# Self-attention, value and output projections in one block, with denominators of two heads inverted as 128x512

**Profile.** One profiled execution on the slowest core, in us unless ns is written; L12 is line 12 of the kernel. 1 busy time (PEld: TensorE's weight loads), 2 busy tenths in 40 slices (PEclk: granted clock), 3 DMA queues, 4 the chain that ended last, 5 costly groups with the idle time before them and its releaser, 6 DMA issues. The chain is left out here.

```text
span 1894.0 us, 24636 instructions; the slowest of 8 cores (1880.4 to 1894.0 us)
## 1 busy us (share of the span) xinstructions
PE 1721.4 (91%) x9270; PEld 1018.3 (54%) x9270; DVE 1190.3 (63%) x1286; ACT 978.8 (52%) x1565; POOL 837.4 (44%) x398
## 2 busy tenths in 40 slices
PE   4999879999999999999999999996979983599999
PEld 2788667774333333333333333334856763378887
DVE  4576624444777677777777777725437745677776
ACT  2234223334666666666666666673315531266675
POOL 0000000004989988999999999971016611000000
PEclk9999989999999999999999999998989996699999
DMA  5699987557654445454544445311733405069995
GB/s 168 224 282 293 301 199 215 178 167 173 140 111 92 94 104 122 105 122 105 122 105 97 96 102 123 86 42 45 259 92 104 131 1 200 6 208 333 337 332 196
DMA packets 171098, 294.15 MB, mean 155 GB/s; under 512 B 14114, under 2 KB 92578, under 8 KB 157602
## 3 DMA queue, kind: packets, MB, share of 16 engines
q1 hardware_dynamic: 170980, 292.58, 54.9%
HBM read 231.37 MB, written 61.16 MB: 154 GB/s over the span
## 5 line engine op out<-in xcount | busy, mean ns | idle before, releaser
L697 DVE CUSTOM_DVE_ANT_0 ps<-ps,xa_bias 128x2048 f32<-128x2048 f32 x256 | 588.7, 2300 | 280.8 <-PE ps L515 280.8
L685 POOL TENSOR_TENSOR xa_sums<-xa_p,xa_sums 128x1024 f32<-128x1024 f32 x294 | 699.0, 2378 | 77.0 <-ACT xa_p L664 40.7
L664 ACT ACTIVATE xa_p<-ps 128x512 f32<-128x512 f32 x1024 | 543.4, 598 | 265.3 <-PE ps L558 261.1
L574 PE MATMUL ps<-xa_p,xa_v 128*32 128x512 f32 x2048 | 377.3, 612 | 0.0
L576 PE MATMUL ps<-xa_p,xa_ones 128*32 128x512 f32 x704 | 372.9, 612 | 0.0
L558 PE MATMUL ps<-xa_q,xa_k 98*128 98x512 f32 x1024 | 347.9, 439 | 1.0 <-ACT xa_q L634 0.7
L558 PEld LDWEIGHTS ps<-xa_q,xa_k 98*128 98x128 f32 x1024 | 167.8, 189 | 266.3 <-ACT xa_p L664 221.3
L685 POOL TENSOR_TENSOR xa_sums<-xa_p 128x1024 f32<-128x1024 f32 x16 | 38.2, 2386 | 451.2 <-ACT xa_p L664 451.1
L515 PE MATMUL ps<-xa_km,xa_qm 32*128 32x512 f32 x1024 | 130.4, 498 | 23.5 <-DVE xa_mx L697 23.5
L595 PE MATMUL ps<-w_wv_hi,xa_k 128*128 128x512 f32 x512 | 132.8, 402 | 20.0 <-DVE xa_k L714 20.0
L1489 DVE TENSOR_TENSOR ex_w_lo<-m_parts,ex_w_hi 128x2048 fp32r<-128x2048 f32 x64 | 146.0, 2282 | 2.2 <-ACT ex_w_hi L1462 2.2
(11 more groups left out here) (201 smaller groups left out, 2309.0 us busy)
## 6 DMA issues: line engine op xcount, KB each, us to landing
m_parts<-in_w_gate_up SPq DMA_DIRECT2D x64, 1024.0 KB, 7.6
xa_k<-scr_k SPq DMA_DIRECT2D x192, 256.0 KB
c_raw<-in_ctx SPq DMA_DIRECT2D x32, 1024.0 KB, 11.7
xa_km<-scr_k SPq DMA_DIRECT2D x64, 256.0 KB, 5.8
scr_v<-xa_p SPq DMA_DIRECT2D x16, 1024.0 KB, 5.7
xa_v<-scr_v SPq DMA_DIRECT2D x32, 512.0 KB, 8.7
scr_k<-proj_khi SPq DMA_DIRECT2D x15, 1024.0 KB, 10.0
scr_k<-proj_klo SPq DMA_DIRECT2D x15, 1024.0 KB, 13.0
```

The source lines that it names most:

```text
L574: nc.tensor.matmul(g["ps"][j * XD:(j + 1) * XD, O, :], m["v"][:, n % 2, tile, :], weights(n, tile), start=(group == 0), stop=(tile + 3 >= ...
L664: nc.scalar.activation(m["p"][:, pair % RING, tile % 2 * BANK:(tile % 2 + 1) * BANK], g["ps"][:, SCORES + slot_of["score", n, tile] % SBAN ...
L685: nc.gpsimd.tensor_tensor(mine, m["p"][:, pair % RING, :], mine if i > 1 else m["p"][:, (n * PAIRS + on_pool[n][0]) % RING, :], ALU.add).t ...
L697: nc.vector.tensor_tensor_reduce(out=products, in0=products, in1=m["bias"][:, c].rearrange("p r x -> p (r x)"), scale=1.0, scalar=-3.0e38, ...
```

**Timings so far.**

| what | value |
|---|---|
| median of 3 runs | 1898.29 us (1893.63 to 1919.15) |
| the profiled execution | 1895.74 us, its span 1894.0 us |
| span of the 8 cores | 1880.4 to 1894.0 us |
| PE busy | 1721.4 us (91%) |
| DVE busy | 1190.3 us (63%) |
| ACT busy | 978.8 us (52%) |
| POOL busy | 837.4 us (44%) |

**Reference program.**

```python
q = (x @ Wq).reshape(b, s, H, DH)      # x normalised by rows; s = 512, 16 heads of 64
k = (x @ Wk).reshape(b, s, H, DH)
v = (x @ Wv).reshape(b, s, H, DH)
scores = jnp.einsum('bqhd,bkhd->bhqk', q, k) * SCALE
attn = jax.nn.softmax(scores, axis=-1)
out = jnp.einsum('bhqk,bkhd->bqhd', attn, v).reshape(b, s, H * DH)
return out @ Wo + bo                   # added to x
```

**Change tried.** The value projection moves from `self_projections` into the block of the attention, at its start and between the parts of head 0, and ScalarE, not VectorE, reads its results. The values of a head lie in a stationary operand of 128 columns: 64 of values, and 64 of ones (zeros in the low part), in an order that alternates with the head. The product so gives outputs by feature for 64 partitions, and 64 equal rows of sums for the other 64. ScalarE copies both into SBUF, two heads to a tile of 128x512, and VectorE inverts the sums of a pair as 128x512, in two halves of 128x256, one in each step, then multiplies and subtracts the rounded part once for each pair. The outputs now lie as the output projection wants them, so that neither turn is made. ScalarE and GpSimd split Wo in steps 3 to 10. The maxima are turned without the separate change of sign, since the row of ones is now -1. The output projection comes at the end of the same block, over chunks of features: six of eight chunks for two row groups before the values of the last head, the others after it.

```diff
-    VOUT = ROWS * SH * SD // BANK
+    VOUT = 0
...
-def self_attention(nc, g, ins, scr, v, out, early):
+def self_attention(nc, g, ins, scr, v, x_hi, x_lo, wv_hi, wv_lo, outs_hi, outs_lo, w_hi, w_lo, raw, bias, early):
+    KW = SH * SD // P
+    VOUT = ROWS * SH * SD // BANK
+    PAIRS = SH // 2
+    Y = [6, 7, 0, 1]
+    PER = QB + 1
+    KEPT = 3
+    HALF = S // 2
+    WFIRST = 3
...
+        def outputs_at(n):
+            return slice(n % 2 * SD, (n % 2 + 1) * SD)
+        def sums_at(n):
+            return slice((1 - n % 2) * SD, (2 - n % 2) * SD)
...
+            def values_lo(n):
+                pool.wait_ge(s["head_hi"], n + 1)
+                nc.gpsimd.tensor_tensor(m["v_lo"][:, n % BUFS, :, outputs_at(n)], v[:, :, n],
+                                        m["v_hi"][:, n % BUFS, :, outputs_at(n)].bitcast(F32), ALU.subtract).then_inc(s["head_lo"], 1)
+            for buf in range(BUFS):
+                nc.gpsimd.memset(words(m["v_hi"][:, buf, :, sums_at(buf)]), 1.0)
+                nc.gpsimd.memset(words(m["v_lo"][:, buf, :, sums_at(buf)]), 0.0)
...
+            for n in range(SH):
+                low_part(n)
+                if n + 2 < SH:
+                    values_lo(n + 2)
+                if WFIRST <= n < WFIRST + KW:
+                    pool.wait_ge(s["w_hi"], n - WFIRST + 1)
+                    nc.gpsimd.tensor_tensor(w_lo[:, n - WFIRST], raw(n - WFIRST), w_hi[:, n - WFIRST].bitcast(F32), ALU.subtract
+                                            ).then_inc(s["w_lo"], 1)
+                if n == SH - ROWS:
+                    pool.wait_ge(s["early"], 16 * len(early))
+                if SH - ROWS <= n:
+                    nc.gpsimd.tensor_tensor(g["x"][:, n - SH + ROWS, :], g["x"][:, n - SH + ROWS, :], bias, ALU.add).then_inc(s["biased"], 1)
...
+            def project_values(n):
+                bank = n if n < QB else O
+                if n > QB:
+                    pe.wait_ge(s["vread"], n)
+                count = 0
+                for x, weights in ((x_hi, wv_hi), (x_lo, wv_hi), (x_hi, wv_lo)):
+                    for k in range(KT):
+                        last = nc.tensor.matmul(g["ps"][:, bank, :], x[:, k, n % QB * P:(n % QB + 1) * P],
+                                                weights[:, k, n // QB * BANK:(n // QB + 1) * BANK], start=(count == 0), stop=(count == 3 * KT - 1))
+                        count += 1
+                last.then_inc(s["vprod"], 1)
...
+            def values(n, t):
+                if t == 0:
+                    pe.wait_ge(s["head_lo"], n + 1)
+                    if n >= 1:
+                        pe.wait_ge(s["kept"], 2 * n)
+                    else:
+                        pe.wait_ge(s["vread"], VOUT)
                 pe.wait_ge(s["low_pool" if t else "low_dve"], n + 1)
                 for c in range(2):
                     for i, (part, vp) in enumerate(((m["hi"], m["v_hi"]), (m["hi"], m["v_lo"]), (m["lo"], m["v_hi"]))):
+                        last = nc.tensor.matmul(g["ps"][:, O, :], vp[:, n % BUFS, 2 * t + c, :],
+                                                part[:, n % 2 * NG + t, c * BANK:(c + 1) * BANK],
                                                 start=(t == 0 and c == 0 and i == 0), stop=(t == NG - 1 and c == 1 and i == 2))
                 last.then_inc(s["pv"], 1)
...
+            def project_outputs(t, chunks):
+                for k in chunks:
+                    for i, (part, weights) in enumerate(((outs_hi, w_hi), (outs_lo, w_hi), (outs_hi, w_lo))):
+                        last = nc.tensor.matmul(g["ps"][:, Y[t], :], part[:, k, t * P:(t + 1) * P], weights[:, k, :],
+                                                start=(k == 0 and i == 0), stop=(k == KW - 1 and i == 2))
+                if KW - 1 in chunks:
+                    last.then_inc(s["prod"], 1)
+            project_values(0)
+            project_values(1)
+            for qb in range(QB - 1):
+                max_product(0, qb)
+            project_values(2)
+            max_product(0, QB - 1)
+            project_values(3)
+            turn_maxima(0)
+            project_values(4)
+            for n in range(SH):
+                scores(n, 0)
+                if n + 1 < SH:
                     for qb in range(QB - 1):
+                        max_product(n + 1, qb)
+                if n > 0:
+                    values(n - 1, 0)
+                else:
+                    project_values(5)
+                if n + 1 < SH:
+                    max_product(n + 1, QB - 1)
+                scores(n, 1)
+                if n == 0:
+                    project_values(6)
+                if n + 1 < SH:
+                    turn_maxima(n + 1)
+                if n > 0:
+                    values(n - 1, 1)
+                else:
+                    project_values(7)
+            pe.wait_ge(s["w_lo"], KW)
+            pe.wait_ge(s["o_lo"], PAIRS - 2)
+            pe.wait_ge(s["ring_out"], SH * PER)
+            for t in (0, 1):
+                project_outputs(t, range(0, KW - 2))
             for t in range(NG):
+                values(SH - 1, t)
+            pe.wait_ge(s["p"], SH * NG)
+            for t in (2, 3):
+                project_outputs(t, range(0, KW - 2))
+            pe.wait_ge(s["o_lo"], PAIRS - 1)
+            for t in range(ROWS):
+                project_outputs(t, [KW - 2])
+            pe.wait_ge(s["o_lo"], PAIRS)
+            for t in range(ROWS):
+                project_outputs(t, [KW - 1])
...
+            def values_hi(n):
...
+                nc.scalar.copy(m["v_hi"][:, n % BUFS, :, outputs_at(n)], v[:, :, n]).then_inc(s["head_hi"], 1)
...
+            def keep_outputs(n):
+                pair, at = n // 2, outputs_at(n)
+                act.wait_ge(s["pv"], (n + 1) * NG)
...
+                nc.scalar.copy(m["o"][at, pair % KEPT, :], g["ps"][at, O, :]).then_inc(s["kept"], 1)
...
+                nc.scalar.copy(m["den"][at, pair % 2, :], g["ps"][sums_at(n), O, :]).then_inc(s["kept"], 1)
+            def outputs_hi(pair):
+                act.wait_ge(s["o"], pair + 1)
+                nc.scalar.copy(outs_hi[:, pair, :], m["o"][:, pair % KEPT, :]).then_inc(s["o_hi"], 1)
...
+            for n in range(SH):
+                if n >= 2:
+                    keep_outputs(n - 2)
+                exps(n, 0)
+                if n == 0:
+                    read_values(5)
+                if n >= 5 and n % 2:
+                    outputs_hi((n - 5) // 2)
+                exps(n, 1)
+                if n == 0:
+                    read_values(6)
+                    read_values(7)
+                if n + 2 < SH:
+                    if n + 2 == SH // 2:
+                        act.wait_ge(s["vread"], VOUT)
+                    values_hi(n + 2)
+                if WFIRST <= n < WFIRST + KW:
+                    act.wait_ge(s["early"], 16 * len(early))
+                    nc.scalar.copy(w_hi[:, n - WFIRST], raw(n - WFIRST)).then_inc(s["w_hi"], 1)
+            keep_outputs(SH - 2)
+            outputs_hi(PAIRS - 2)
+            keep_outputs(SH - 1)
+            outputs_hi(PAIRS - 1)
...
+            def invert(pair, half):
+                at = slice(half * HALF, (half + 1) * HALF)
+                dve.wait_ge(s["kept"], 4 * pair + 4)
+                nc.vector.reciprocal(m["den"][:, pair % 2, at], m["den"][:, pair % 2, at]).then_inc(s["inv"], 1)
+            def divide(pair):
+                dve.wait_ge(s["inv"], 2 * pair + 2)
+                nc.vector.tensor_tensor(m["o"][:, pair % KEPT, :], m["o"][:, pair % KEPT, :], m["den"][:, pair % 2, :], ALU.mult).then_inc(s["o"], 1)
+            def outputs_lo(pair):
+                dve.wait_ge(s["o_hi"], pair + 1)
+                nc.vector.tensor_tensor(outs_lo[:, pair, :], m["o"][:, pair % KEPT, :], outs_hi[:, pair, :].bitcast(F32), ALU.subtract
+                                        ).then_inc(s["o_lo"], 1)
...
+            def accumulate(t):
+                dve.wait_ge(s["prod"], t + 1)
+                nc.vector.tensor_tensor(g["x"][:, t, :], g["ps"][:, Y[t], :], g["x"][:, t, :], ALU.add).then_inc(s["added"], 1)
+                dve.wait_ge(s["added"], t + 1)
+                nc.vector.bn_stats(g["stats"][:, t, :], g["x"][:, t, :]).then_inc(s["stats"], 1)
+                dve.wait_ge(s["stats"], t + 1)
+                nc.vector.bn_aggr(g["moments"][:, t, :], g["stats"][:, t, :])
+            nc.vector.memset(words(m["k2"][SD:SD + 1]), -1.0).then_inc(s["ones"], 1)
             for qb in range(QB):
+                read_max(0, qb)
+            read_row(0)
+            for n in range(SH):
+                if n + 1 < SH:
+                    for qb in range(QB - 1):
+                        read_max(n + 1, qb)
+                if n >= 3:
+                    invert((n - 3) // 2, 1 - n % 2)
+                if n + 1 < SH:
+                    read_max(n + 1, QB - 1)
+                    read_row(n + 1)
+                low_part(n)
+                if n >= 4 and n % 2 == 0:
```

(169 more changed lines are left out.)

113 lines of the change are left out of this document (36 added, 77 removed).

**Estimate beforehand.** The prediction took TensorE to bound the middle of the stage, with each step a chain after the change. Its terms, -9 at the front, +8 over the heads and -14 at the end, gave -15 us: 1883 us, range 1865 to 1900.

**Effect.** New time over old: 0.9977, so close to no change.

The kernel takes 1891.74 us (median of 20 runs, lowest 1886.99) against 1895.75 us before (median of 20 runs): a ratio of 0.9977, 95% interval 0.9966 to 0.9988. That is 4 us gained, outside the uncertainty, where 15 were forecast. In some executions the cores of one die show a lower clock and take longer: the medians given here are over all runs, while every ratio, and the times of the kernel before on other chips further down, are of the undisturbed runs alone.

A forecast was written before the change was run, and what follows sets the result against it.

The forecast's parts named there:

- the front: From the keys' last product to the second head's scores: values cover the load, 36 us instead of 45, 9 us saved.
- the heads: Steps over 12 heads cost 10 us more, two heads without an inversion give 2 back: 8 us lost.
- the end: From the last head's values to the last moments: about 30 us instead of 43.5, 14 us saved.
- The gap ahead of the values: Between the last keys and the first tile of values, stores no longer hidden: estimated at 6 us.
- Half an inversion: VectorE's work between a head's third and fourth maximum: assumed 1.7 us; at 3.4 us the kernel ends at about 1903.
- a step of the heads as a chain of 8.4 us: Scores, maxima, half an inversion, fourth maximum, turn and values follow one another: 8.4 us a step against 7.58.

**Why the prediction was wrong: a wait between VectorE and GpSimd that it had no term for.**

The forecast was 1883 us, 15 us gained; the kernel took 1891.74 us, inside the forecast range of 1865 to 1900 us and on the forecast side, but with 4 us gained. Three parts were forecast: 9 us gained at the front, 8 lost over the heads, 14 gained at the end. Measured they are 12.1 gained, 23.3 lost and 14.6 gained, 3.4 us in sum: only the heads were far off. The main cause of the small gain: in the steps over the heads VectorE stood still behind GpSimd. The two engines subtract one half each of the low part of a head's probabilities, and GpSimd's was often under way when VectorE came to its own. One added wait that lets VectorE go first, with all work kept, took the 14 steps from the second to the last head from 128.1 to 110.6 us, and the kernel from 0.9977 to 0.9878 of the time before (on another chip). Those 17.5 us are more than the 11 us by which the forecast gain was missed.

- **The front was forecast to save 9 us by laying the value projection over the load of head 0.** It saved 12.1 us: the cut between the last keys and the row of maxima of head 1 fell from 42.9 to 30.8 us. By the forecast's own marks, from the last product of the keys to the scores of the second head, it saved 10 us (45 to 34.8; 36 were forecast). The gap ahead of the values was 4.59 us instead of the estimated 6.
- **The end was forecast to save 14 us by dropping the turns and starting the output projection in the same block.** It saved 14.6 us (52.0 to 37.4, from the row of maxima of the last head to the last moments).
- **Half an inversion was assumed to take 1.7 us.** It took 1.74 us. From 4 columns (0.17 us) to 256 (1.74 us) a column of an inversion costs 6.2 ns, against about 1.0 ns in an addition (0.17 us at 4 columns, 0.69 at 512), a factor of 6. The Trainium skill (VectorE: DVE Perf Modes, the walkthrough of the 8-slice pipeline) names a repeat count of 8 for the reciprocal; the factor measured here is 6.
- **The step that failed: a step of the heads as a chain of 8.4 us, and 8 us lost over the heads.** They lost 23.3 us, with steps of 8.9 to 10.5 us from the fifth on. The forecast chain led from the turn of the maxima to the next maximum over TensorE alone (values 1.4 us, then scores and first product 1.4 us). VectorE's own work in that stretch, the copy of the row, the low part of the probabilities and the multiplication or subtraction of outputs, had no term. With VectorE's low part first in every step, both ways end together: VectorE is free when the first product is done, 0.45 us after it began, the step measures 8.0 us, and the heads lose 5.8 us (104.8 to 110.6). In the kernel as changed VectorE is held by GpSimd on its way and takes the maxima up to 2.1 us after the product began. It is held in the low part (up to 2.38 us instead of 1.23) and in the multiplication (up to 1.77 instead of 0.69). The longer chain brings VectorE to its low part after GpSimd has begun its own, not 0.22 us before. Adding only the inversion to the kernel before did this too: in 11 of 14 steps the low part took 3.1 us, and the heads grew by 29.6 us for 22.6 us of inversion.
- **The inversion's own price.** With VectorE made to go first, the heads took 110.6 us with the inversions and 96.3 us with all but 4 columns of each left out: 14.3 us for 12 inversions. Against the 104.8 us before, the rest of the change so gives 8.5 us over the heads, and the inversions take 14.3. With the order of the two engines left alone, leaving the inversions out gave only 11.2 us, as the waiting grew while they shrank.
- **TensorE's clock was not in the sum.** In the middle of the heads it was granted in full before the change and in the kernel with VectorE's low part first (the ordered kernel), and not after the change. Stretches of 20 us, with busy time of each engine in the page's order, then granted clock, DMA share and GB/s, first of the kernel before:

```profile
1440.00:1460.00 20.00, 20.00 (x110) 13.85 (x109) 15.21 (x28) 10.42 (x11) 11.60 (x12) 1.00 0.31 92
```

The same view of the kernel after, two stretches:

```profile
1440.00:1460.00 20.00, 16.29 (x65) 11.36 (x64) 15.91 (x17) 12.21 (x17) 11.86 (x8) 0.85 0.27 80
...
1480.00:1500.00 20.00, 16.47 (x64) 11.28 (x64) 15.71 (x17) 11.28 (x16) 10.74 (x7) 0.84 0.27 80
```

And of the kernel after with GpSimd's half behind VectorE's:

```profile
1440.00:1460.00 20.00, 17.62 (x85) 13.13 (x86) 15.95 (x20) 15.12 (x23) 10.01 (x7) 1.00 0.41 118
```

After the change TensorE waits 1.96 us for the fourth maximum in one of these steps, and the turn then takes 1.77 us in place of 1.03; a share of 0.84 is a mixture of 2.4 and 1.2 GHz. In the ordered kernel the wait is 1.20 us and the turn takes 1.03. On the slowest core the turns grew by 3.0 us (14.5 to 17.5). With 12.8 us of longer VectorE operations that accounts for 15.8 of the 19.0 us between this core's heads (129.6) and the ordered ones (110.6). This split between waiting and clock is worked out from the traces of single cores; no run shows it. But the waiting costs time without the clock: two kernels with the inversions cut to 4 columns differ only in whether GpSimd waits for VectorE. Both have the clock in full in the middle of the heads, and their heads take 96.3 us with that wait and 116.9 without it, 20.6 us more. With the inversion behind the fourth maximum and all work kept, the clock was full as well, VectorE's low parts were held for 16.5 us, and the heads took 119.9 us. Why the clock fell only after the change stays open.

**What to carry to other kernels.**

Where two engines that delay each other meet in every step, note which begins first and by how much: a lead of 0.22 us carried the kernel before, and an inversion of 1.74 us in VectorE's chain turned it round. Let the engine with slack wait for the other one explicitly; here one wait, with the same work, was worth 17.5 us in the heads, more than four times what the whole change brought. Count the work of every engine in a step as a way of its own, even where it is hidden: with that wait in place, TensorE's way to the next maximum and VectorE's ended together. And price a piece of work with that order kept: here, taking it out with the order left alone showed 11.2 us where 14.3 were its price with the order kept, and adding it to the kernel before cost 29.6 us for 22.6 us of work.

**What the runs showed of the hardware.**

A VectorE operation with two operands in SBUF (the chip's on-chip memory) and a GpSimd operation on SBUF did not run side by side, they queued: begun 0.35 us after GpSimd's 2.40 us, VectorE's 1.23 us became 3.14; begun 0.22 us before it, VectorE kept 1.23 us and GpSimd's grew to 3.27. The Trainium skill (SBUF — State Buffer, the section on the two sides) says that the first to start of two such operations holds a shared pair of ports as an exclusive lock for the whole instruction, and the other is blocked. With that the trace agrees, in both orders (3.14 and 3.27 us). The reciprocal, with one operand in SBUF, took 1.74 us with GpSimd busy (all 12 in the heads of the kernel in which GpSimd waits for VectorE's half) or not (10 of 12 after the change).
